# FFN kernel with LoRA gates: the correction products reshaped, split in three rounds and moved in the order

### What is the reference?

```python
def cond(x, language_ids, W, Wr, A, B):       # x (8, 128, 512), W (512, 512), Wr (8, 512), A (8, 16, 512), B (8, 512, 16)
    base = jnp.einsum('btd,od->bto', x, W)
    logits = jnp.einsum('btd,ed->bte', x, Wr) + 5.0 * one_hot(language_ids, 8)[:, None]
    topw, topi = jax.lax.top_k(logits, 2)
    gates = jnp.sum(jax.nn.one_hot(topi, 8) * jax.nn.softmax(topw)[..., None], axis=-2)
    h = jnp.einsum('btd,erd->bter', x, A)
    return base + 2.0 * jnp.einsum('bter,bte,eor->bto', h, gates, B)

def ffn(x, W_base, b_base, W_router, A, B):   # the same, with a bias and no language
    ...

def reference(x, ids, ...):
    return x + ffn(cond(x, ids, ...), ...)
```

### What does the change do?

The three matmuls of a correction become two: one whose moving operand is the high and the low part of cw side by side (272 columns), one with the low part of the gates (136 columns), each tile in a bank of its own. VectorE therefore adds two halves. Three rounds share three banks, so TensorE waits for VectorE's adds between them, and puts p1(1) and four lora1 there. Round 0 waits for the first half of g_lo alone; the low part of b2 is made behind VectorE's adds of round 0; transposes(1, ...) stand directly behind p7(1).

```diff
--- before.py
+++ after.py
@@ -44,9 +44,10 @@
 BANK_B = (5, 6, 0, 1, 7)
 BANK_SMALL = (2, 3, 4)
 BANK_C22, BANK_C12, BANK_C11, BANK_C21 = (5, 1), (6, 2), (7, 3), (0, 4)
-BANK_T = (3, 4, 4, 3)
-
-CORRECTIONS = [(2, 0, 3), (3, 3, 6), (4, 6, 8)]
+BANK_T = (3, 1, 3, 4)
+
+BANK_CORR = 2
+CORRECTIONS = [(0, 3), (3, 6), (6, 8)]
 BANK_LAST = 5
 Q = HT // 2
 
@@ -100,7 +101,8 @@
         xt_h, xt_l = sb("xt_h", [P, HALVES, KC, HT], f32r), sb("xt_l", [P, HALVES, KC, HT], f32r)
 
 
-        cw_h, cw_l = sb("cw_h", [P, NS, C0 + JW], f32r), sb("cw_l", [P, NS, C0 + JW], f32r)
+        cw = sb("cw", [P, 2, NS, C0 + JW], f32r)
+        cw_h, cw_l = cw[:, 0], cw[:, 1]
 
         zb_h, zb_l = sb("zb_h", [P, 3, JW], f32r), sb("zb_l", [P, 3, JW], f32r)
         m12 = sb("m12", [P, 2, JW], f32)
@@ -363,10 +365,15 @@
                                                         ALU.mult, ALU.add))
                     rows, scores = small[:, :, 0:ER], logit
                 else:
-                    for n, (bank, a, b) in enumerate(CORRECTIONS):
+                    for n, (a, b) in enumerate(CORRECTIONS):
                         dve.wait_ge(corr_done, n + 1)
-                        add(second[:, a:b, :], ps[:, bank, 0:(b - a) * SM].rearrange("p (t c) -> p t c", c=SM),
-                            small[:, a:b, SM:2 * SM]).then_inc(corr_added, 1)
+                        banks = ps[:, BANK_CORR:BANK_CORR + b - a, 0:2 * SM]
+                        then(add(second[:, a:b, :], banks[:, :, 0:SM], small[:, a:b, SM:2 * SM]))
+                        add(second[:, a:b, :], banks[:, :, SM:2 * SM], second[:, a:b, :]).then_inc(corr_added, 1)
+                        if n == 0:
+                            dve.wait_ge(in_b2, 16)
+                            dve.wait_ge(b2_hi, 1)
+                            lo(b2_l[:], b2[:], b2_h[:]).then_inc(b2_lo, 1)
                     dve.wait_ge(corr_added, len(CORRECTIONS))
                     rows, scores = second[:, :, 0:ER], second[:, :, ER:SM]
                 for i in range(NB):
@@ -475,9 +482,6 @@
             gates(0)
             lo_gated(0, 0)
             lo_gated(0, 1)
-            dve.wait_ge(in_b2, 16)
-            dve.wait_ge(b2_hi, 1)
-            lo(b2_l[:], b2[:], b2_h[:]).then_inc(b2_lo, 1)
             gates(1)
             lo_gated(1, 0)
             lo_gated(1, 1)
@@ -593,12 +597,15 @@
                 last.then_inc(tr_done, 1)
 
             def corrections(n):
-                bank, a, b = CORRECTIONS[n]
+
+                a, b = CORRECTIONS[n]
                 for i in range(a, b):
                     h, c = i // TILES, (i % TILES) * P
-                    last = product(ps[:, bank, (i - a) * SM:(i - a + 1) * SM],
-                                   [t[0][:, h, c:c + P] for t in (gt_h, gt_l)],
-                                   [t[:, KC, SM:2 * SM] for t in (cw_h, cw_l)], True, True)
+                    bank = BANK_CORR + i - a
+                    nc.tensor.matmul(ps[:, bank, 0:2 * SM].rearrange("p (s c) -> p s c", s=2), gt_h[0][:, h, c:c + P],
+                                     cw[:, :, KC, SM:2 * SM], start=True, stop=False, skip_group_check=True)
+                    last = nc.tensor.matmul(ps[:, bank, 0:SM], gt_l[0][:, h, c:c + P], cw_h[:, KC, SM:2 * SM],
+                                            start=False, stop=True, skip_group_check=True)
                 last.then_inc(corr_done, 1)
 
 
@@ -661,26 +668,32 @@
             p4(0, BANK_C21[0])
 
 
+            pe.wait_ge(g_lo, 1)
+            corrections(0)
+            pe.wait_ge(g_lo, 2)
             p1(1)
-            pe.wait_ge(g_lo, 2)
-            for n in range(len(CORRECTIONS)):
-                corrections(n)
             pe.wait_ge(corr_added, 1)
+            corrections(1)
+            lora1(0)
+            lora1(1)
+            pe.wait_ge(corr_added, 2)
+            corrections(2)
+            lora1(2)
+            lora1(3)
+            pe.wait_ge(corr_added, 3)
             p5(1)
             p6(1)
             p3(1)
             p7(1)
-            lora1(0)
-            lora1(1)
-            pe.wait_ge(corr_added, 3)
             transposes(1, 0)
             transposes(1, 1)
-            for n in (2, 3, 4, 6):
-                lora1(n)
-            pe.wait_ge(g_lo, 4)
+            lora1(4)
+            lora1(6)
+            pe.wait_ge(g_lo, 3)
             p2(1)
             lora1(5)
             pe.wait_ge(b2_lo, 1)
+            pe.wait_ge(g_lo, 4)
             p4(1, BANK_C21[1], 0, Q).then_inc(p4_done, 1)
             for n in range(6):
                 lora2(n)
```

### Where does the old version spend its time?

The page is one execution under the profiler, slowest core; times in us unless marked ns, Lnnn a source line. Parts: engine busy times, 40 slices in busy tenths (PEclk is TensorE's granted clock), DMA queues, the critical chain, the costliest instruction groups (busy, mean ns, idle before and its releaser), DMA issues.

```text
span 72.1 us, 1136 instructions
## 1 busy us (share of the span) xinstructions
PE 68.5 (95%) x407; PEld 60.5 (84%) x407; DVE 50.1 (69%) x124; ACT 33.0 (46%) x59; POOL 11.3 (16%) x15
## 2 busy tenths in 40 slices
PE   5989999999999999999999999999999999999950
PEld 2269999999999999999888888898887988888940
DVE  0175299479999999999999846949991240089920
ACT  5256574689989991892653035210513500000050
POOL 4000000000000000000000049950008990000000
PEclk9999999999999999999999999999999999999999
DMA  0999999970000000000000000000000000009875
GB/s 8 295 302 365 408 427 418 427 277 10 0 0 0 5 0 0 0 0 0 0 0 0 0 9 0 0 5 0 0 0 9 0 0 0 0 0 370 325 288 180
DMA packets 3173, 7.45 MB, mean 103 GB/s; under 512 B 608, under 2 KB 992, under 8 KB 2912
## 3 DMA queue, kind: packets, MB, share of 16 engines
q1 hardware_dynamic: 3168, 7.38, 27.3%
HBM read 5.28 MB, written 2.10 MB: 102 GB/s over the span
## 4 chain that ended last, share of the span: by engine, by line
PE 91%; DMA 4%; ACT 1%; issue 0%
PE ps L503 26%; PE ps L505 25%; PE ps L504 25%; PE ps L618 4%; PE ps L622 4%; PE ps L621 4%; DMA s<-in_s 4%; PE ps L591 2%; ACT s_h L254 1%; ACT xt L314 1%
## 5 line engine op out<-in xcount | busy, mean ns | idle before, releaser
L194 POOL TENSOR_TENSOR xt<-xt,s 128x512 f32<-128x512 f32 x8 | 10.5, 1342 | 47.6 <-DVE gated L399 47.6
L329 DVE TENSOR_TENSOR s_l<-s,s_h 128x1024 fp32r<-128x1024 f32 (+5 forms) x11 | 10.1, 934 | 2.8 <-ACT s_h L254 2.7
L250 ACT COPY s<-ps 128x512 f32<-128x512 f32 x8 | 4.7, 587 | 12.8 <-PE ps L505 12.8
L503 PE MATMUL ps<-cw_h,xt_h 128*128 128x272 f32 x32 | 9.3, 289 | 0.0
L504 PE MATMUL ps<-cw_l,xt_h 128*128 128x272 f32 x32 | 9.2, 288 | 0.0
L505 PE MATMUL ps<-cw_h,xt_l 128*128 128x272 f32 x32 | 9.2, 287 | 0.0
L414 DVE SCALAR_TENSOR_TENSOR xt<-ps,bias,xt 128x512 f32<-128x512 f32 x7 | 5.0, 747 | 4.9 <-PE ps L505 4.9
L254 ACT CAST s_h<-s 128x256 fp32r<-128x256 f32 (+4 forms) x7 | 4.6, 670 | 3.7 <-DMA s<-in_s 3.6
L314 ACT ACTIVATE xt<-ps,bias 128x256 f32<-128x256 f32 x2 | 0.9, 473 | 11.5 <-PE ps L505 11.5
L504 PEld LDWEIGHTS ps<-cw_l,xt_h 128*128 128x128 f32 x32 | 6.0, 189 | 0.0
L505 PEld LDWEIGHTS ps<-cw_h,xt_l 128*128 128x128 f32 x32 | 6.0, 188 | 0.0
(11 more groups left out here) (122 smaller groups left out, 173.4 us busy)
## 6 DMA issues: line engine op xcount, KB each, us to landing
xt<-in_xt SPq DMA_DIRECT2D x2, 1024.0 KB, 9.5
out<-xt SPq DMA_DIRECT2D x7, 256.0 KB, 2.0
s<-in_s SPq DMA_DIRECT2D x2, 516.0 KB, 5.7
m2b<-in_m2b SPq DMA_DIRECT2D x1, 512.0 KB, 6.9
s<-in_s SPq DMA_DIRECT2D x1, 324.0 KB, 3.7
m<-in_m SPq DMA_DIRECT2D x1, 272.0 KB, 7.1
s<-in_s SPq DMA_DIRECT2D x1, 260.0 KB, 2.6
s<-in_s SPq DMA_DIRECT2D x1, 256.0 KB, 2.8
```

Of the source, the lines that this page charges most:

```text
L194: nc.gpsimd.tensor_tensor(result[:, h, j, :], result[:, h, j, :], terms[:, n, :], ALU.add).then_inc(x_plus, 1)
L250: nc.scalar.copy(terms[:, n, :], ps[:, bank, :]).then_inc(term_out, 1)
L329: return nc.vector.tensor_tensor(out, whole, hi.bitcast(f32), ALU.subtract)
L503: nc.tensor.matmul(out, lhs[0], rhs[0], start=start, stop=False, skip_group_check=again)
```

### What were the times without the change?

| | before |
|---|---|
| time, median of 3 runs | 74.51 us (74.03 to 74.6) |
| profiled execution | 73.95 us, span 72.1 us |
| PE busy | 68.5 us (95%) |
| PE weight loads busy | 60.5 us (84%) |
| DVE busy | 50.1 us (69%) |
| ACT busy | 33.0 us (46%) |
| POOL busy | 11.3 us (16%) |
| chain that ended last | PE 91%, DMA 4%, ACT 1% |

### What did the forecast say?

TensorE was taken to bound the kernel from p1(1) to the last lora1 before p4(1). Saving -0.75, wait +0.4 and about +0.05 summed to -0.3 us: 74.2 us, range 73.6 to 74.7.

### Faster or slower?

The edit saved 0.61% of the run time.

| | before | after |
|---|---|---|
| time, median of 22 runs each | 74.48 us | 74.05 us |
| ratio to before, 95% interval | | 0.9939 (0.9915 to 0.9963) |
| profiled execution | 73.95 us, span 72.1 us | 73.65 us, span 71.9 us |
| PE busy | 68.5 us (95%) | 68.2 us (95%) |
| PE weight loads busy | 60.5 us (84%) | 59.3 us (83%) |

What follows compares the result with a forecast made beforehand.

Steps and rivals of the forecast that it cites:

- The wait: Before round 2: the adds of round 1 end near 49.4 to 49.5, TensorE is ready near 49.1, so it waits 0.4 us.
- the costs where rounds begin and end: A term of about 0.05 us added to the sum, with no place or reason given.
- The saving, forecast at 0.75 us: TensorE's corrections: 8 products of 272 and 8 of 136 columns take 1.85 us instead of 2.63, 0.75 us less.
- The b2 subtract, estimated at 1.2 us: VectorE, behind round 0's adds: 1.69 us beside GpSimd's adds, which end at 47.95; here estimated 1.2 us, to 48.2.
- the adds of round 0 end when p1(1) does: Before round 1: two adds of 0.58 us bring corr_added 1 near 46.95, when p1(1) ends; hardly a wait.
- round 2 hides behind lora1(2) and lora1(3): After round 2: its adds are covered by TensorE's lora1(2) and lora1(3); no wait was counted.
- the transposes do not wait: Behind p7: the gates are ready near 56 and p7 ends near 57.0, so the transposes don't wait.
- the halves behind them: ScalarE's and VectorE's chain after the transposes starts behind the copy of P7, ends near 59.2, just when lora1(4) and lora1(6) end.
- The slower side: b2 subtract stays 1.69 us, two adds slower; TensorE waits at corr_added 1, 2 and g_lo 3, 1.5 us together: 75.3 us.

### Why was the prediction right?

The forecast was 74.2 us, and 74.05 us was measured: 0.43 us faster than before, by the ratio 0.9939 (0.9915 to 0.9963), where 0.3 us was forecast. Direction, place and saving were right. The wait was sized at 0.4 us and came to under 0.2, and the costs where rounds begin and end, which the sum had at no more than 0.05 us, came to 0.08. So the forecast erred to the slow side, by the wait.

**The main cause.** The corrections need 16 products in place of 24. Each product has its own load of 128 weight columns, and one of 136 columns or fewer costs about 0.11 us whatever it streams. Products of 272 columns stand 0.12 us apart, which is what 272 columns cost at the rate of the 512-column products (0.23 us each), so two narrow products side by side cost hardly more than one of them did. The three rounds hold TensorE for 1.99 us instead of 2.63. With the three products of 136 columns and the single add put back in the new order, the stretch from the first product of p4(0) to the first of p4(1) took 18.28 us, against 17.71 with the change and 18.24 before; so in this stretch it is the products, not the order. (The time of that run, 74.26 us, ratio 0.9981 with 0.9948 to 1.0014, leans the same way, but its interval overlaps that of the change.) With the pair cut from 272 and 136 columns to 136 and 8, a pair still took 0.22 us for 0.24; with one product left out for each tile the rounds lost 0.10 us per product. TensorE: Matmul & The Clock Gate, section LDWEIGHTS, in the Trainium skill puts a load at the number of its columns divided by 1.2, in ns, by which 107 ns is the estimate for one of these. The 136-column products of the kernel before, 0.11 us apart, agree. That the load, and not some other fixed cost of a product, sets the 0.11 us is not shown: no run changed the size of a load.

**The saving, forecast at 0.75 us, was there.** Without their waits the three rounds come to 0.69 + 0.69 + 0.46 = 1.84 us, for 1.85 forecast and 2.63 before (the sum took the difference, 0.78, as 0.75). But there are seams: the first 512-column product behind a round has 0.27 to 0.28 us to the next start instead of 0.23, three times over, where the kernel before had one of 0.29. That is 0.08 us more, for "about 0.05" that the sum held without a reason. In part it is only moved: a round also opens with short distances, and with three products put back the rounds were 0.09 us shorter than before and the stretch 0.04 us longer.

**The wait for VectorE, forecast at 0.4 us, was under 0.2 us, and it hides.** It was forecast before round 2, as TensorE waiting for the adds of round 1. In the trace no matmul has idle time before it, but the weight loads that open rounds 1 and 2 could not run ahead: they began with their products, 0.06 us behind the end of VectorE's adds, with 0.29 and 0.28 us of idle time before them, and the two rounds are 0.08 and 0.07 us longer than without, and begin 0.02 and 0.01 us late. Before round 2 the forecast set two chains against each other. From the end of round 0's adds VectorE needed 49.40 - 47.17 = 2.23 us (b2 subtract, two adds) and not 2.5: the subtract began 0.08 us before the add ahead of it had ended and the next add 0.08 us before the subtract had, and the forecast had rounded the rest up. TensorE needed 49.46 - 47.23 = 2.23 us for round 1 and two lora1 and not 2.1, since round 1 opened late (0.08 us) and has a seam behind it (0.05 us). So -0.79 + 0.15 + 0.03 + 0.08 = -0.53 us, which is what the stretch lost (18.24 to 17.71). VectorE has no slack in this layout: with the cut columns TensorE waited 0.18 us before round 2, with one product left out 0.68 us, and a saving of 0.82 us in the rounds then shortened the stretch by 0.20 us.

**The b2 subtract, estimated at 1.2 us, took 1.20 us, and that was luck.** The estimate gave no rule by which GpSimd's adds slow the subtract. In the traces it is done 0.55 us behind the end of the GpSimd add that it meets (48.29 against 47.74 with the change). By that rule and the end of the adds in the kernel before, 47.95, it would have ended at 48.50 and not at the forecast 48.2. But the four adds took 5.02 us and not 5.46 this time, since the subtract no longer fell between two of them, and that made up for their 0.23 us later start.

**What was right as told:** the adds of round 0 end when p1(1) does (they end at 47.17, forecast 46.95, with the stretch begun 0.25 us later; the next round starts at 47.23); round 2 hides behind lora1(2) and lora1(3); the transposes do not wait; the halves behind them are through near 59.1 (forecast 59.2), just before p2(1) wants them.

**The slower side** did not come in the form forecast, a b2 subtract of 1.69 us behind round 0's adds and waits of 1.5 us in all. But waits of that size are near, and the order is what keeps them away. With the b2 subtract ahead of round 0's adds the kernel took 75.11 us, ratio 1.0101 (1.0043 to 1.0159), with one wait of 1.0 us; with round 0 behind both halves of the gated rows it took 74.28 us, ratio 0.9983 (0.9951 to 1.0014), and in the trace the 0.4 us wait was not absorbed. With the new products in the old order of the queue it took 79.68 us, ratio 1.0687 (1.0586 to 1.0788): three waits of 1.0 to 1.3 us for two adds each, and a fall of the clock.

**What stays open:** the times and the stretches do not agree to better than 0.3 us. Against the kernel before, the run with three products put back was 0.1 us faster by its ratio (0.9981, 0.9948 to 1.0014) and 0.04 us slower by its stretch. By their ratios the runs with the cut columns (0.9901) and with one product left out (0.9873) were some 0.3 and 0.5 us faster than the changed kernel (0.9939), but their stretches were shorter by 0.03 and 0.20 us only. Each gap is inside the intervals, so it may be noise. Whether something outside the stretch differs as well, the single traces don't show; the price of the products is therefore read from the stretches and not from the times.

### What carries over to other kernels?

Count products, each with its weight load, and not columns where the moving operand is narrow (136 columns here; at 272 the columns already set the price): two narrow products that share their weights are cheaper as one over both operands side by side, even if another engine must add the halves, as long as nobody waits for the adding. The addition has a latency, so the rounds need independent work of TensorE between them, at least as long as that engine's whole chain, other instructions in its queue included. Price the seams as well, and look at the weight loads: a wait too short to show between matmuls shows as idle time before a load. A gain that rests on two engines meeting to within 0.1 us is gone as soon as one instruction is moved in either queue: the b2 subtract in its old place turned 0.4 us of gain into 0.7 us of loss.

### What did the runs show of the hardware?

- **A just-missed semaphore costs TensorE more than it seems.** With the wait met early the weight load started 0.19 us ahead of its product and the next product came 0.14 us behind; where VectorE's add ended only 0.06 us before the product began, load and product started together and the next came 0.23 us behind. The same 0.23 stood where round 0 had waited 0.4 us. Near p2(1) a load began 0.09 us ahead of its product, also 0.06 us behind what it waited for, and no time was lost there, between products of 512 columns.
- **A VectorE operation on two SBUF operands ends by the GpSimd operation that it meets.** The b2 subtract took 1.69 us in the kernel before, 1.20 us with the change, 1.52 us with one product left out, and 0.71 us where it started 0.15 us before the end of GpSimd's last add. Whenever it had started, it ended 0.55 or 0.56 us behind the end of the add that was running when it came, in all eight traces: that of the kernel before ran from 44.97 for 1.29 us, and the subtract, from 45.12, ended at 46.81. The add behind that one then took 1.73 us (from 46.22) instead of 1.29, and the four together 5.46 us instead of 5.02. The correction adds, which read PSUM and SBUF, took 0.58 us beside GpSimd and without it. SBUF — State Buffer, section SBUF: two separate sides, in the Trainium skill says that the two engines share a pair of ports under an exclusive lock, held for a whole instruction, when VectorE has two SBUF inputs. The ends and the longer add agree with that; no run was made to test it by itself.
- **Waits of TensorE can cost more than their length.** In the run with the new products in the old order TensorE did two rounds of some 0.7 us, each with a wait of 1.3 us behind it. In the second of these waits the granted clock fell from 1.00 to 0.50 of full speed, 1.2 GHz, at about 50.25, and came back at about 57.1, after some 3.7 us of dense products. Those took 0.43 us each instead of 0.23. In the runs with a single wait of 0.4 to 1.0 us it stayed at 1.00.
